# Adaptive-layernorm block with linear attention and a routed feed-forward: the second layernorm's rows by one ScalarE activation, its vectors folded in the set-up, the output by three GpSimd steps behind the queries' product

### Which function is being tuned?

```
x: (8, 1024, 256);  c: (8, 256);  mod = (silu(c) @ wmod).reshape(8, 6, 1, 256)
sa, ca, ga, sb, cb, gb = mod[:, 0..5];  ga, gb: clamped away from zero (|.| >= 0.25)
h = layernorm(x) * (1 + ca) + sa
x = x + ga * attention(h)        # linear attention, 16 heads, its own out_ln at the end
h = layernorm(x) * (1 + cb) + sb
x = x + gb * ffn(h)
# ffn(h): w = h @ router_w + router_b; thr = 128th largest w of a batch
#   the 127 largest tokens go through a small attention and an MLP (proc = x2 * w)
#   every token: + h * (w <= thr) ; selected ones also + proc
```

### What was edited?

The modulation rows kept in DRAM grow from 7 to 10 per batch: (1+cb)*gb, sb*gb and (1+cb)*router_w are folded once in the set-up. Per tile, ScalarE makes xn = (x1 - mean) * rstd with one activation; GpSimd makes its shift and scale; VectorE makes the router weight straight from xn, a slot later; and GpSimd makes ob = (x1 + sb*gb) + xn*((1+cb)*gb) in three steps placed after qz two slots on. The low half of z moves behind the state update on GpSimd. The constant part of the weight, sum(sb*router_w) + router_b, is made once per batch in part "wf" from the vectors of mod_f. The broadcast of mod_b is split in two, and transfers of outputs are issued a slot later.

```diff
@@ sync: transfers
             def load_mod_b(b):
+                after(sp, xb_ready, b * NT)
+                after(sp, x1_ready, b * NT)
+                after(sp, w_ready, b * NT)
+                sp.dma_start(mod_b[:, 0:3, :], mod_dram[bass.ds(b, 1), 4 * D:7 * D].to_broadcast([P, 3 * D])
+                             ).then_inc(mod_b_loaded, 16)
+
+            def load_mod_o(b):
                 after(sp, ob_ready, b * NT)
-                sp.dma_start(mod_b[:], mod_dram[bass.ds(b, 1), 2 * D:7 * D].to_broadcast([P, 5 * D])
-                             ).then_inc(mod_b_loaded, 16)
+                sp.dma_start(mod_b[:, 3:5, :], mod_dram[bass.ds(b, 1), 2 * D:4 * D].to_broadcast([P, 2 * D])
+                             ).then_inc(mod_o_loaded, 16)
             def load_mod_f(b):
                 sp.wait_ge(s["yo_ready"], b + 1)
-                sp.dma_start(mod_f[:], mod_dram[bass.ds(b, 1), 4 * D:7 * D].to_broadcast([P, 3 * D])
+                sp.dma_start(mod_f[:], mod_dram[bass.ds(b, 1), 6 * D:10 * D].to_broadcast([P, 4 * D])
                              ).then_inc(mod_f_loaded, 16)
...
             batch(B - 1, False, True)
+            store(B - 1, NT - 2)
             store(B - 1, NT - 1)
             load_mod_f(B - 1)
@@ gpsimd
+            def x_scale(t):
+                pool.wait_ge(var4, t + 1)
+                after(pool, xn_ready, t)
+                step(pool.tensor_tensor(x_shift[:], mv[:, 3, 0:1], minus[:], ALU.mult))
+                link(pool.tensor_tensor(rs[:, 3:4], mv[:, 3, 1:2], nhalf[:], ALU.pow))
+                pool.tensor_tensor(x_shift[:], x_shift[:], rs[:, 3:4], ALU.mult).then_inc(rstd4, 1)
+
+            def put_out(b, i):
...
+                step(pool.tensor_tensor(ob[:, i % 2, :], x1[:, i % 4, :], mod_b[:, 4, :], ALU.add))
+                pool.wait_ge(xn_ready, t + 1)
+                link(pool.tensor_tensor(xa[:], xn[:], mod_b[:, 3, :], ALU.mult))
+                pool.tensor_tensor(ob[:, i % 2, :], ob[:, i % 2, :], xa[:], ALU.add).then_inc(ob_ready, 1)
@@ gpsimd slot_work
                 pool.tensor_tensor(qz, zcum, qT, ALU.mult).then_inc(qz_ready, 1)
+                if t >= 2:
+                    put_out(b if i >= 2 else b - 1, (i - 2) % NT)
                 hook(4 * i)
...
                     power(rs[:, 2:3], mv[:, 2, 1:2], var3, t, rstd3)
-                if tail:
-                    power(rs[:, 3:4], mv[:, 3, 1:2], var4, t, rstd4)
                 if ahead:
                     z_scale(t + 3)
-                    z_low(t + 3)
...
                     pool.memset(Sc[:, 0, 0:1], 0.0).then_inc(state_ready, 1)
+                if ahead:
+                    z_low(t + 3)
+                if tail:
+                    x_scale(t - 1)
                 hook(4 * i + 2)
-                if tail:
-                    pool.wait_ge(h2_ready, t)
...
-                    link(pool.tensor_tensor(ob[:, (i - 1) % 2, :], h2[:], mod_b[:, 4, :], ALU.mult))
-                    pool.tensor_tensor(ob[:, (i - 1) % 2, :], ob[:, (i - 1) % 2, :], x1[:, (i - 1) % 4, :],
-                                       ALU.add).then_inc(ob_ready, 1)
@@ scalar
+            def x_norm(t, n):
+                act.wait_ge(rstd4, t + 1)
+                after(act, ob_ready, t)
+                after(act, w_ready, t)
+                act.activation(xn[:], x1[:, n, :], ACT.Identity, bias=x_shift[:, 0:1], scale=rs[:, 3:4]
+                               ).then_inc(xn_ready, 1)
...
                     z_high(t + 3)
+                if not (first and i == 0):
+                    x_norm(t - 1, (i - 1) % 4)
@@ vector
-            def tail_g(b, i):
...
-                step(dve.scalar_tensor_tensor(h2t[:], x1[:, i % 4, :], mv[:, 3, 0:1], mod_b[:, 2, :], ALU.subtract,
-                                              ALU.mult))
-            def tail_h(b, i):
...
-                dve.scalar_tensor_tensor(h2[:], h2t[:], rs[:, 3:4], mod_b[:, 3, :], ALU.mult, ALU.add
-                                         ).then_inc(h2_ready, 1)
-            def tail_i(b, i):
-                dve.wait_ge(h2_ready, b * NT + i + 1)
-                step(dve.tensor_tensor_reduce(wj[:], h2[:], rw_row[:], 1.0, 0.0, ALU.mult, ALU.add, w_all[:, i:i + 1]))
+            def tail_i(t):
+                dve.wait_ge(xn_ready, t + 1)
+                dve.tensor_tensor_reduce(wj[:], xn[:], mod_b[:, 2, :], 1.0, 0.0, ALU.mult, ALU.add,
+                                         w_all[:, t % NT:t % NT + 1]).then_inc(w_ready, 1)
@@ vector slot_work
                     ln_1b()
+                if t >= 2:
+                    tail_i(t - 2)
                 if i > 0:
                     hook(4 * i - 1)
                 key_sums(t, i)
...
-                    tail_f()
-                    tail_g(b1, i1)
+                    tail_f(b1 * NT + i1)
                 gated_output(t)
                 hook(4 * i + 2)
-                if tail:
-                    sync()
-                    tail_h(b1, i1)
-                    tail_i(b1, i1)
@@ vector part "wf"
-                    fl(dve.tensor_scalar(wf[:], w_all[:], rb_col[:, 0:1], None, ALU.add))
+                    dve.wait_ge(mod_f_loaded, (b + 1) * 16)
+                    fl(dve.tensor_tensor_reduce(fj[:], mod_f[:, 2, :], rw_row[:], 1.0, 0.0, ALU.mult, ALU.add,
+                                                w_const[:, 0:1]))
+                    fl(dve.tensor_scalar(w_const[:], w_const[:], rb_col[:, 0:1], None, ALU.add))
+                    dve.wait_ge(w_ready, (b + 1) * NT)
+                    fl(dve.tensor_scalar(wf[:], w_all[:], w_const[:, 0:1], None, ALU.add))
```

More of the change, by code:

```diff
@@ L76, in adaln_kernel @@
     FC = F // P
-    NMOD = 7
+    NMOD = 10
     assert HD == QUAD and DC == 2 and G == 4 and E == 512 and NT == 8 and F == 1024
@@ L164, in adaln_kernel @@
         mod_b = sb("mod_b", [P, 5, D])
-        mod_f = sb("mod_f", [P, 3, D])
+        mod_f = sb("mod_f", [P, 4, D])
         xt = sb("xt", [P, NT, D])
@@ L200, in adaln_kernel @@
         x1 = sb("x1", [P, 4, D])
-        h2t = sb("h2t", [P, D])
-        h2 = sb("h2", [P, D])
+        xn = sb("xn", [P, D])
+        xa = sb("xa", [P, D])
+        x_shift = sb("x_shift", [P, 1])
+        w_const = sb("w_const", [P, 1])
+        f_shift = sb("f_shift", [P, 1])
         wj = sb("wj", [P, D])
@@ L265, in adaln_kernel @@
         w_junk2 = g3
-        modr = qkt[:].rearrange("p a g t -> p (a g t)")[:, 0:NMOD * D].rearrange("p (n d) -> p n d", n=NMOD)
+        modr = bigf[:, 0:NMOD * D].rearrange("p (n d) -> p n d", n=NMOD)
         ang, kq = (t[:].rearrange("p (n h) a d -> p n (h a d)", n=2)[:, :, 0:8 * PT] for t in (rA, rB))
@@ L291, in adaln_kernel @@
         mod_a_loaded = sem("mod_a_loaded")
-        mod_b_loaded = sem("mod_b_loaded")
+        mod_b_loaded, mod_o_loaded = sem("mod_b_loaded"), sem("mod_o_loaded")
         mod_f_loaded = sem("mod_f_loaded")
@@ L312, in adaln_kernel @@
         var3, rstd3, xb_ready, y_used = sem("var3"), sem("rstd3"), sem("xb_ready"), sem("y_used")
-        x1_ready, rstd4, h2_ready = sem("x1_ready"), sem("rstd4"), sem("h2_ready")
+        x1_ready, rstd4, xn_ready = sem("x1_ready"), sem("rstd4"), sem("xn_ready")
+        w_ready = sem("w_ready")
         var4 = sem("var4")
@@ L319, in adaln_kernel @@
         names = ("wf_ready wbc_psum wbc_ready rank_ready rmin_ready rmin_psum ge_ready pre_psum onehot_ready idx_psum "
-                 "idx_ready x1s_loaded mrow_loaded trig_loaded trig_stored fvar frstd fms frms hn_ready mT_psum mT_ready "
+                 "idx_ready x1s_loaded mrow_loaded trig_loaded trig_stored fvar frstd fnorm fms frms hn_ready mT_psum mT_ready "
                  "msel_psum hnT_psum hnT_ready msel_ready ang_ready trig_ready qkv_psum rope_ready vf_ready "
@@ L425, in batch @@
                                      ).then_inc(s["trig_stored"], 16)
-                    if i == 1 and not first:
+                    if i == 0 and not first:
                         load_mod_f(b - 1)
@@ L433, in batch @@
                         load_x(b + 1, i + 4 - NT)
-                    if i > 0:
-                        store(b, i - 1)
+                    if i == 1:
+                        load_mod_b(b)
+                    if i > 1:
+                        store(b, i - 2)
                     elif not first:
-                        store(b - 1, NT - 1)
-                    if i == 0:
-                        load_mod_b(b)
+                        store(b - 1, NT - 2 + i)
+                    if i == 1:
+                        load_mod_o(b)
             for i in range(4):
@@ L555, in z_low @@
                 pool.tensor_tensor(zhl[:, 1, :], z[:], zhl[:, 0, :], ALU.subtract).then_inc(zl_ready, 1)
+            def x_scale(t):
[5 more added lines that the diff above has]
+            def put_out(b, i):
+                t = b * NT + i
+                if i == 0:
+                    pool.wait_ge(mod_o_loaded, (b + 1) * 16)
+                pool.wait_ge(x1_ready, t + 1)
+                if t >= 2:
```

(76 more changed lines are left out.)

### What does the profiler show before the change?

The page is one execution under the profiler, slowest core; times in us unless marked ns, Lnnn a source line. Parts: engine busy times, 40 slices in busy tenths (PEclk is TensorE's granted clock), DMA queues, the critical chain, the costliest instruction groups (busy, mean ns, idle before and its releaser), DMA issues. The chain is left out here.

```text
span 1693.5 us, 43647 instructions
## 1 busy us (share of the span) xinstructions
PE 1356.9 (80%) x17544; PEld 911.3 (54%) x17544; DVE 1304.0 (77%) x3017; ACT 660.8 (39%) x1286; POOL 771.1 (46%) x1138
## 2 busy tenths in 40 slices
PE   3388998788888798788988888798987889797344
PEld 1155555466555565466654665465654655465233
DVE  6589899777988789777997779877897879875421
ACT  2433445243523445243433345234442435333211
POOL 3444554643554344643555354633546345633210
PEclk8599999899988999898988989899988998998656
DMA  6000011100111001100101001100101001100000
GB/s 203 30 8 23 27 36 39 43 24 14 45 19 44 17 21 39 39 27 11 48 16 47 14 20 43 34 26 17 49 15 40 20 23 43 31 17 11 26 16 4
DMA packets 66840, 53.70 MB, mean 32 GB/s; under 512 B 33040, under 2 KB 60336, under 8 KB 66640
## 3 DMA queue, kind: packets, MB, share of 16 engines
q1 hardware_dynamic: 41136, 44.29, 8.3%
q0 software_dynamic: 25504, 6.63, 2.3%
HBM read 32.26 MB, written 18.40 MB: 30 GB/s over the span
## 5 line engine op out<-in xcount | busy, mean ns | idle before, releaser
L541 POOL TENSOR_TENSOR rs<-mv,nhalf 128x1 f32<-128x1 f32 x192 | 110.1, 573 | 321.0 <-DVE mv L1376 320.8
L737 PE MATMUL ps<-Whl,zT 128*128 128x512 f16 x512 | 210.3, 411 | 16.2 <-POOL stage L536 9.2
L739 PE MATMUL ps<-Whl,zT 128*128 128x512 f16 x512 | 208.1, 406 | 0.0
L740 PE MATMUL ps<-Whl,zT 128*128 128x512 f16 x512 | 206.5, 403 | 0.0
L584 POOL TENSOR_TENSOR gate<-gate,rec 128x512 f32<-128x512 f32 x64 | 67.2, 1050 | 251.1 <-DVE rec L1451 250.9
L796 PE MATMUL ps<-Wo_s,ogT 128*128 128x256 f32 x512 | 154.3, 454 | 10.8 <-DVE qk_e L1420 9.1
L1174 ACT ACTIVATE k_nat<-ps 128x512 f32<-128x512 f32 x64 | 38.2, 597 | 272.6 <-PE ps L866 272.6
L796 PEld LDWEIGHTS ps<-Wo_s,ogT 128*128 128x128 f32 x512 | 112.2, 230 | 37.5 <-DVE qk_e L1420 19.0
L1120 ACT ACTIVATE z<-hbuf,z_shift,rs 128x256 f32<-128x256 f32 x64 | 38.4, 600 | 219.5 <-POOL z_shift L549 193.3
L790 PE MATMUL ps<-blocks,qkt 128*128 128x4 f32 x512 | 71.3, 262 | 51.9 <-POOL qkt L578 46.4
L790 PEld LDWEIGHTS ps<-blocks,qkt 128*128 128x128 f32 x512 | 70.9, 209 | 75.2 <-POOL qkt L578 65.3
(11 more groups left out here) (328 smaller groups left out, 3509.5 us busy)
## 6 DMA issues: line engine op xcount, KB each, us to landing
xt<-in_L_attn_x_dram SPq DMA_DIRECT2D x64, 128.0 KB, 3.6
out_dram<-ob SPq DMA_DIRECT2D x64, 128.0 KB, 1.7
x_rows<-x SPq DMA_DIRECT2D x64, 128.0 KB, 2.0
mod_b<-mod_rows SPq DMA_DIRECT2D x8, 640.0 KB, 4.4
mod_f<-mod_rows SPq DMA_DIRECT2D x8, 384.0 KB, 5.0
Wf<-in_L_ffn_w_dram SPq DMA_DIRECT2D x2, 1024.0 KB, 9.3
mod_a<-mod_rows SPq DMA_DIRECT2D x8, 256.0 KB, 3.7
big<-in_L_wmod_dram SPq DMA_DIRECT2D x1, 1536.0 KB
```

The lines of the kernel that those rows point to most:

```text
L541: pool.tensor_tensor(dst, src, nhalf[0:dst.shape[0], :], ALU.pow).then_inc(done, 1)
L737: pe.matmul(ps[:, bank, :], zT[:, i % 2, 0, c, :], Whl[:, 0, c, nn], start=(first and c == 0), stop=False)
L739: pe.matmul(ps[:, bank, :], zT[:, i % 2, 0, c, :], Whl[:, 1, c, nn], start=False, stop=False)
L740: mm = pe.matmul(ps[:, bank, :], zT[:, i % 2, 1, c, :], Whl[:, 0, c, nn], start=False, stop=(not first and c == DC - 1))
```

### How fast was the old version?

| | |
|---|---|
| median, range | 1699.09 us, 1693.7 to 1706.06 |
| profiled execution: own time, span | 1695.18 us, 1693.5 us |
| busy, share of the span | PE 1356.9 us (80%), DVE 1304.0 (77%), POOL 771.1 (46%), ACT 660.8 (39%) |
| from 80 to 1600 us | PE 1290.4 us, DVE 1238.1, POOL 723.8, ACT 620.0 |
| from 1600 us to the end (last feed-forward alone) | 94 us, PE 40.9, DVE 19.0 |
| GpSimd output steps L620, L621 | 853 and 747 ns each, x63 |
| GpSimd idle before the gate product L584 | 251.1 us over 64 tiles, nearly all for the reciprocal (DVE rec) |
| GpSimd power steps L541 | 573 ns each, x192 |

### Did it help?

Faster: a run takes 0.77% less time than it did.

The changed kernel took 1684.43 us (median of 20 runs, 1680.51 to 1687.94), the kernel before 1695.29 us (20 runs beside them). The ratio is 0.9923, 95% interval 0.9907 to 0.9939: 0.77% faster, some 13 us.

The account below looks back on a forecast made before the run. TensorE was taken to set plain tiles, VectorE those with heavy feed-forward parts of the previous batch. 1699 - 20 + 8 + 9 + 2 = 1698, shaded to 1696 us for less GpSimd contention; 1662 to 1732 us in 8 of 10 cases.

Parts of the forecast that it names:

- the class called likeliest: Whole kernel: time within 1% of before, chance 0.38; faster or slower by over 1%, 0.31 each.
- VectorE's two passes: VectorE loses two layernorm passes, 0.51 and 0.48 us per tile; a quarter to half of TensorE's waits goes, 20 us off.
- GpSimd's output steps: The three output steps, about 2.4 us, fit into GpSimd's 3.9 us mean wait for the reciprocal.
- The activation's place: ScalarE's new activation delays the query copy about 1 us; half the tiles may lose 0.2 to 0.4 us: 8 us on.
- The query copy's delay: Strongest way to the slower side: ScalarE's 1 us query copy delay paid in nearly every tile, giving about 1740 us.
- The end: Weights need a vector loaded after the last output store: about 3 us more, 5.0 us load, a reduction; 9 us later.
- The other end, the set-up: Set-up and the row selection together add 2 us.

### Why was the prediction right in its range and wrong in two of its terms?

The time of 1684.4 us lies in the range of 1662 to 1732 us, and the change of 0.77% in the class called likeliest, within 1%. The point, 1696 us, was 12 us too high. That it came so near is in good part luck: one term put at nearly nothing was worth 25 us, another counted at 8 us cost 28, and the two nearly cancelled. The main cause of the outcome: the change takes about 45 us out of the kernel and gives about 34 back, 28 of it by the place of one activation in ScalarE's order and of VectorE's weight sum, which waits for it, and 6 by a load that comes late at the end.

- **VectorE's two passes: counted at 20 us, measured at 19 to 23 us.** Put back into the changed kernel they cost 1.11% (19 us); left out of the kernel with only the output steps moved, they brought 1.37% (23 us). They were 63 us of work, so about a third of it counted. The size was right, the way only in part. The prediction took the gain out of TensorE's waits. With the passes put back the wait of the bias matmuls for VectorE's gated product did grow, from 24.4 to 36.3 us, but others shrank: over the tile loop TensorE stood still 201.4 us in place of 200.7 us, and was busy 1271.5 us in place of 1251.3 us with the same 17016 matmuls, at a mean granted clock of 0.92 in place of 0.93. The 20 us came as slower matmuls and hardly as waits.
- **GpSimd's output steps: counted at nearly nothing, measured at 25 us. This step failed.** The prediction said that the three steps fit into GpSimd's 3.9 us mean wait for the reciprocal, and asked only what they cost in the new place. That they fit is mostly right: GpSimd still waits 152.1 us there in the changed kernel, 251.1 us before. It did not ask what they had cost in the old one. With the two steps moved alone, the kernel before went from 1698.87 to 1668.76 us; the ratio of 0.9853 (0.9816 to 0.9890) makes it 25 us. They stood at the end of GpSimd's slot. In the first two slots of most batches GpSimd ran from there without a gap into the next queries' product, and TensorE waited for that product: in one slot 1.59 us before, 0.49 us with the steps moved. The kernel before's own groups hinted at it, with 46.4 us of the wait of the denominators' matmuls released by this product; 35.8 us were left with the steps moved. That wait is only part of the gain. Over the loop, which got 28.0 us shorter, TensorE's idle time fell from 205.3 to 190.4 us and its busy time from 1267.9 to 1254.7 us. The transfers that moved with the steps were not tried apart.
- **The activation's place: the way was right, the size was not. Counted at 8 us, measured at 28 us together with the place of the weight sum.** The prediction had the query copy 1 us later behind the activation and half the tiles with slack for it. In five tiles of the first batch the query copy does come 0.79 us later on average relative to the last reciprocal, and the copy of v 0.44 us. Moving the activation behind the tanh copy in six of eight slots, with the weight sum behind the reciprocal, took the kernel to 1656.88 us (ratio 0.9758 against 0.9923). Of the loop's 28.1 us, 15.5 are waits of TensorE and 12.5 busy time. The scores' wait for v alone is not the account of it: it fell from 21.9 to 2.1 us there (3.9 us before the change), but to 1.1 us also with the activation just behind the copy of v, and that run gained 2.5 us, with an uncertainty of 7 us, as one slot with the feed-forward's exponentials got 1.85 us longer per batch: there the exponentials had come to stand behind the activation. The query copy's delay was named as the way to the slower side, with 1740 us; it did happen, at about half of that price. What the weight sum's place is worth by itself stays open.
- **The end: counted at 9 us, measured at 8.1 us in the trace.** Issuing the load ahead of the last two stores gave 0.37% (6 us, with an uncertainty as large) back, and in the trace the weights then came 5.6 us behind the last x1 in place of 11.1 us.
- **The other end, the set-up: counted with 2 us.** The first reciprocal came at 91.25 us in place of 90.46 us, but in other runs with the same set-up it came at up to 93.9 us, so that this size stays open; the row selection was not measured apart.

In sum: -25 (output steps) - 19 to 23 (passes) + 28 (the activation's place) + 6 (late load) is -10 to -14 us, and the measured change is -13 us, with an uncertainty of 3 us. The differences of ratios are taken times 1697 us, and each has an uncertainty of 4 to 7 us, so that the agreement is better than the terms allow to expect.

### What carries over to other kernels?

When steps move from one place of an engine's order to another, price both places: what the new one delays, and what had been waiting behind the old one; an engine that is half idle over the span (46% busy here) can still be the last to arrive at one point of every tile. An activation that needs a scale from another engine belongs behind all on its engine that TensorE waits for, since what follows it shares its wait (125.4 us here): behind the copies but ahead of the exponentials it gained 2.5 us, no more than the noise, behind both 28 us, with the weight sum moved alike. Read TensorE's busy time over the loop beside its waits: two passes cut on VectorE were worth some 20 us, and TensorE's total wait did not fall by them. And a vector that is needed first in the last stage is loaded ahead of the last stores.

### What did the runs show of the hardware that was not expected?

A wait of TensorE can cost twice, by itself and by slower matmuls behind it. In the kernel before, a wait of 1.59 us, in a stretch of 4 us of which it was busy 2.41 us, was followed by 4.4 us at a mean granted clock of 0.61, a mixture of its two levels of 1.2 and 2.4 GHz, and eight matmuls took 3.27 us; with the wait at 0.49 us the clock stayed at 1.00 and they took 1.99 us.

But the length of the wait just ahead does not settle it. Ahead of one group of matmuls, behind the feed-forward's exponentials, the kernel before waits 2.71 us in each of seven batches. Two of them:

```profile
955.54 2.04 PE L982 MATMUL ps<-ident,big 127*127 127x127 f32 x8 [2.71 <-ACT big L1248]
957.51 2.09 PE L806 MATMUL ps<-qkt 32*128 32x128 f32 x32
```

```profile
1150.47 1.12 PE L982 MATMUL ps<-ident,big 127*127 127x127 f32 x8 [2.71 <-ACT big L1248]
1151.53 1.17 PE L806 MATMUL ps<-qkt 32*128 32x128 f32 x32
```

The granted clock was 1.00 while TensorE worked ahead of both waits (950 to 952.5 and 1145 to 1147.7 us), and 0.50 and 1.00 behind them (955.5 to 959.5 and 1150.5 to 1154 us). The scores took 1.99 us or more in four of the seven batches of the kernel before, in none of the kernel with the output steps moved and the passes left out, and in none of the changed kernel, all at waits of 2.70 or 2.71 us; with the wait at 3.20 us (the activation behind the copy of v) they took 1.9 us or more in all seven. What decides between the two levels is not shown here.

The Trainium skill, "TensorE: Matmul & The Clock Gate", Part 1, says that an array that has been idle is let through at half its clock until it has been busy again. The trace agrees on the two speeds (2.09 against 1.17 us for the same 32 matmuls), and shows them change within a loop in which TensorE is busy 86% of the time (1267.9 of 1473.1 us).

Over that loop the same 17016 matmuls took 1267.9 us before, 1251.3 us with the change, 1271.5 us with VectorE's passes put back into it, and 1232.2 us with the output steps moved and the passes left out, at mean granted clocks of 0.92, 0.93, 0.92 and 0.95. So of the 21.1 us that the change took off the loop, some 17 are shorter busy time and some 5 shorter waits of TensorE. Two passes on VectorE cost TensorE 20 us of busy time while its total wait stayed the same within 1 us.
